# Four adapted layers on eight cores: another order of the opening loads, an earlier gather, and 52 warming products instead of 62

### What is the reference?

```python
# x: (8, 256, 1024); layer 0: W (1024, 1024), rank 16
x = x + (x @ W.T + b + (x @ A0[id0]) @ B0[id0] * 2.0)
# layer 1: gated feed-forward, 1024 -> 2752 -> 1024
gate = x @ W_gate.T + adapter;  up = x @ W_up.T + adapter
x = x + (silu(gate) * up) @ W_down.T + adapter
# layers 2 and 3: low-rank only
x = x + (x @ B2[id2].T) @ A2[id2].T
x = x + (x @ B3[id3].T) @ A3[id3].T
```

### Which lines change?

The queue of SyncE now loads the row ids first, then unit 0 whole, `x` in two halves, units 1, 2 and 3 whole, and then pairs of units (1 MB) from units 4 and 5 on, these without waiting for `x` to be split. ScalarE and VectorE split unit 0 in one piece, `x` in four equal parts after it, and unit 1 in three parts. GpSimd issues the `a0` gather after two of its memsets; the `b0` gather now waits until unit 0 is split, and the `agu` gather until `x` is. VectorE works out the row ids before its first split. There are 52 warming products where there were 62.

```diff
-EARLY = 3
+EARLY = 2
...
-X_PARTS = [(0, 1), (1, 3), (3, 5), (5, 8)]
-W_PARTS = [(0, 0, 2), (0, 2, 4), (0, 4, 6), (0, 6, 8), (1, 0, 4), (1, 4, 8), (2, 0, 8), (3, 0, 8)]
+X_PARTS = [(0, 2), (2, 4), (4, 6), (6, 8)]
+W_PARTS = [(0, 0, 8), (1, 0, 2), (1, 2, 5), (1, 5, 8), (2, 0, 8), (3, 0, 8)]
...
-WARM_UP = 62
+WARM_UP = 52
...
 SyncE:
-            for n, (u, a, b) in enumerate(W_PARTS):
-                c = slice(a * P, b * P)
-                sp.dma_start(raw_unit(u)[:, c], weights[u // 2][:, u % 2 * UNIT + a * P:u % 2 * UNIT + b * P]
-                             ).then_inc(first_in[n], 16)
-                if n == 0:
-                    load_x(0)
-                if n + 1 < len(X_PARTS):
-                    load_x(n + 1)
-            sp.wait_ge(x_split, len(X_PARTS))
-            for u in range(2 * EARLY - 2, 2 * EARLY):
+            sp.dma_start(ids_rule_sb[:], ids_rule).then_inc(ids_in, 16)
+            for u in range(2 * EARLY):
                 sp.dma_start(raw_unit(u), weights[u // 2][:, u % 2 * UNIT:(u % 2 + 1) * UNIT]
-                             ).then_inc(first_in[len(W_PARTS) + u % 2], 16)
+                             ).then_inc(first_in[u], 16)
+                if u == 0:
+                    for n in range(2):
+                        k = slice(n * KH // 2, (n + 1) * KH // 2)
+                        sp.dma_start(res[:, k, :], x[:, k, :]).then_inc(x_in[n], 16)
...
 GpSimd:
-            pool.dma_start(ids_rule_sb[:], ids_rule).then_inc(ids_in, 16)
             pool.dma_start(bias_mask_sb[:], bias_mask).then_inc(bias_mask_in, 16)
...
-            for t in (a_first[:, :, GRP:P], b_first[:], r_gate[:], r_up[:], bgu_f[:, FULL * P:NF * P], fold_rows[:],
-                      fold_low[:], ad_f[:, :, 0:GRP]):
+            for t in (a_first[:, :, GRP:P], b_first[:]):
+                nc.gpsimd.memset(t.bitcast(F32), 0.0).then_inc(zeroed, 1)
+            pool.wait_ge(rows_known, 1)
+            gather(G_A0, a0_raw[:], a0)
+            for t in (r_gate[:], r_up[:], bgu_f[:, FULL * P:NF * P], fold_rows[:], fold_low[:], ad_f[:, :, 0:GRP]):
                 nc.gpsimd.memset(t.bitcast(F32), 0.0).then_inc(zeroed, 1)
...
-            pool.wait_ge(rows_known, 1)
-            gather(G_A0, a0_raw[:], a0)
+            pool.wait_ge(split_done, split_count(0))
             gather(G_B0, b_raw[0:GRP], b0)
+            pool.wait_ge(x_split, len(X_PARTS))
             gather(G_AGU, agu_raw[:], agu)
...
 ScalarE (VectorE likewise; its find_rows() now comes ahead of the loop):
                 first_hi(n)
-                if n == 0:
-                    first_x_hi(0)
-                if n + 1 < len(X_PARTS):
-                    first_x_hi(n + 1)
+                if W_PARTS[n][2] == KH and W_PARTS[n][0] == 0:
+                    for part in range(len(X_PARTS)):
+                        act.wait_ge(x_in[2 * X_PARTS[part][0] // KH], 16)
+                        first_x_hi(part)
```

More of the change, by code:

```diff
@@ L182, in adapted_layers @@
         bias_mask_in = sem("bias_mask_in")
-        x_in = [sem(f"x_in{k}") for k in range(len(X_PARTS))]
-        first_in = [sem(f"first_in{n}") for n in range(len(W_PARTS) + 2)]
+        x_in = [sem(f"x_in{n}") for n in range(2)]
+        first_in = [sem(f"first_in{u}") for u in range(2 * EARLY)]
         raw_in = [sem(f"raw_in{s}") for s in range(RAWS)]
@@ L264, in _ @@
         def _(sp):
-            def load_x(n):
-                k = slice(*X_PARTS[n])
-                sp.dma_start(res[:, k, :], x[:, k, :]).then_inc(x_in[n], 16)
-            for n, (u, a, b) in enumerate(W_PARTS):
-                c = slice(a * P, b * P)
-                sp.dma_start(raw_unit(u)[:, c], weights[u // 2][:, u % 2 * UNIT + a * P:u % 2 * UNIT + b * P]
-                             ).then_inc(first_in[n], 16)
-                if n == 0:
-                    load_x(0)
-                if n + 1 < len(X_PARTS):
-                    load_x(n + 1)
-            sp.wait_ge(x_split, len(X_PARTS))
-            for u in range(2 * EARLY - 2, 2 * EARLY):
-                sp.dma_start(raw_unit(u), weights[u // 2][:, u % 2 * UNIT:(u % 2 + 1) * UNIT]
-                             ).then_inc(first_in[len(W_PARTS) + u % 2], 16)
+            sp.dma_start(ids_rule_sb[:], ids_rule).then_inc(ids_in, 16)
+            for u in range(2 * EARLY):
+                sp.dma_start(raw_unit(u), weights[u // 2][:, u % 2 * UNIT:(u % 2 + 1) * UNIT]
+                             ).then_inc(first_in[u], 16)
[3 more added lines that the diff above has]
+                        sp.dma_start(res[:, k, :], x[:, k, :]).then_inc(x_in[n], 16)
             for q in range(EARLY, N_LOADS):
@@ L425, in unit_hi @@
                 s, q = (u // 2) % RAWS, u // 2
[L426 to L429, removed]
+                act.wait_ge(raw_in[s], 16 * (q // RAWS + (s >= EARLY)))
                 if u == U_DT:
@@ L441, in first_hi @@
                 c = slice(a * P, b * P)
-                act.wait_ge(first_in[n], 16)
+                act.wait_ge(first_in[u], 16)
                 rounded(whi[:, u, c], raw_unit(u)[:, c]).then_inc(hi_done, 1)
@@ L500, in first_x_hi @@
                 k = slice(*X_PARTS[n])
-                act.wait_ge(x_in[n], 16)
                 rounded(xhi[:, k, :], res[:, k, :]).then_inc(x_hi, 1)
@@ L728, in find_rows @@
                 nc.vector.tensor_tensor(bgu_rows[:], bgu_rows[:], bgu_rule[:, 1, :], ALU.add).then_inc(rows_known, 1)
+            find_rows()
             for n in range(len(W_PARTS)):
@@ L733, in _ @@
                 first_lo(n)
[L734 to L738, removed]
+                if W_PARTS[n][2] == KH and W_PARTS[n][0] == 0:
+                    for part in range(len(X_PARTS)):
+                        first_x_lo(part)
             dve.wait_ge(bias_mask_in, 16)
```

### Where does the old version spend its time?

The page is one execution under the profiler, slowest core; times in us unless marked ns, Lnnn a source line. Parts: engine busy times, 40 slices in busy tenths (PEclk is TensorE's granted clock), DMA queues, the critical chain, the costliest instruction groups (busy, mean ns, idle before and its releaser), DMA issues.

```text
span 243.0 us, 3577 instructions; the slowest of 8 cores (242.2 to 243.0 us)
## 1 busy us (share of the span) xinstructions
PE 235.0 (97%) x1400; PEld 208.2 (86%) x1400; DVE 160.3 (66%) x250; ACT 129.9 (53%) x215; POOL 19.7 (8%) x35
## 2 busy tenths in 40 slices
PE   7999899999999999999999999999999999999990
PEld 7977789888888888888888888889988888888980
DVE  1636899789866687657888657866856665565221
ACT  3444673678755666545777547755744334333011
POOL 8500110003500100000300000000000000000000
PEclk9999999999999999999999999999999999999997
DMA  6899798339996755555696555555584557500005
GB/s 130 193 297 307 253 255 260 94 120 287 289 317 197 224 182 173 175 173 173 187 283 224 173 177 166 170 173 181 182 194 156 183 170 232 184 3 0 3 0 173
DMA packets 8624, 44.43 MB, mean 183 GB/s; under 512 B 1088, under 2 KB 1744, under 8 KB 4384
## 3 DMA queue, kind: packets, MB, share of 16 engines
q1 hardware_dynamic: 7344, 40.11, 54.1%
q0 software_dynamic: 1120, 3.84, 6.0%
q10 hardware_dynamic: 144, 0.26, 0.3%
HBM read 43.16 MB, written 1.05 MB: 182 GB/s over the span
## 4 chain that ended last, share of the span: by engine, by line
PE 86%; DMA 5%; SPq 3%; DVE 2%; ACT 1%; issue 1%; ACTq 0%
PE acc L800 78%; PE proj L800 8%; DMA raw<-in_weights 5%; SPq L271 2%; DVE wlo L562 1%; ACT whi L357 1%; SPq L267 1%; DVE b_first L571 1%; ACT res L552 0%; DVE r_uv L654 0%; ACT rows_hi L357 0%; DVE rows_sum L650 0%; ACTq L435 0%
## 5 line engine op out<-in xcount | busy, mean ns | idle before, releaser
L800 PE MATMUL acc<-x_both,whi 128*128 128x512 f32 (+1 forms) x400 | 136.6, 385 | 0.3 <-DVE wlo L562 0.3
L562 DVE TENSOR_TENSOR wlo<-raw,whi 128x1024 fp32r<-128x1024 f32 (+2 forms) x76 | 88.6, 1167 | 30.8 <-ACT whi L357 30.8
L800 PE MATMUL acc<-x_both,wlo 128*128 128x256 f32 x384 | 107.5, 280 | 0.0
L357 ACT ACTIVATE whi<-raw 128x1024 fp32r<-128x1024 f32 (+2 forms) x76 | 76.4, 1007 | 19.0 <-PE acc L800 13.4
L800 PEld LDWEIGHTS acc<-x_both,whi 128*128 128x128 f32 x400 | 73.9, 188 | 14.7 <-DVE wlo L562 1.4
L800 PEld LDWEIGHTS acc<-x_both,wlo 128*128 128x128 f32 x384 | 72.5, 189 | 1.3
L800 PE MATMUL acc<-act_both,whi 128*128 128x512 f32 (+1 forms) x189 | 59.6, 370 | 0.0
L800 PE MATMUL acc<-act_both,wlo 128*128 128x256 f32 x168 | 47.0, 280 | 0.0
L800 PEld LDWEIGHTS acc<-act_both,whi 128*128 128x128 f32 x189 | 34.1, 188 | 5.8
L800 PEld LDWEIGHTS acc<-act_both,wlo 128*128 128x128 f32 x168 | 31.7, 189 | 0.1
L357 ACT ACTIVATE x_both<-res 128x256 fp32r<-128x256 f32 (+2 forms) x20 | 9.2, 461 | 35.6 <-DVE res L677 16.7
(11 more groups left out here) (124 smaller groups left out, 163.5 us busy)
## 6 DMA issues: line engine op xcount, KB each, us to landing
raw<-in_weights SPq DMA_DIRECT2D x33, 1024.0 KB, 5.6
raw<-in_weights SPq DMA_DIRECT2D x4, 512.0 KB, 11.6
out_y<-res SPq DMA_DIRECT2D x3, 256.0 KB, 3.3
raw<-in_weights SPq DMA_DIRECT2D x4, 128.0 KB, 5.5
res<-in_x SPq DMA_DIRECT2D x2, 256.0 KB, 5.1
raw<-in_weights SPq DMA_DIRECT2D x2, 256.0 KB, 9.0
raw<-in_last_weights SPq DMA_DIRECT2D x1, 512.0 KB, 3.8
res<-in_x SPq DMA_DIRECT2D x1, 384.0 KB, 6.7
```

What stands on the lines that cost most here:

```text
L357: return nc.scalar.activation(dst, src, ACT.Copy, scale=scale)
L562: return nc.vector.tensor_tensor(dst, src, hi.bitcast(F32), ALU.subtract)
L800: return pe.matmul(dst, stationary, moving, start=start, stop=stop)
```

### How fast was the old version?

| what | value |
|---|---|
| median of 3 runs | 246.37 us (246.32 to 246.7) |
| the profiled execution | 244.81 us, span 243.0 us on the slowest core |
| TensorE busy | 235.0 us, 97% of the span |
| TensorE weight loads | 208.2 us, 86% |
| VectorE busy | 160.3 us, 66% |
| ScalarE busy | 129.9 us, 53% |
| GpSimd busy | 19.7 us, 8% |
| HBM traffic | 43.16 MB read, 1.05 MB written |
| chain that ended last | TensorE 86%, DMA 5%, SyncE's queue 3%, VectorE 2% |

### Faster or slower?

Change in run time: -0.31%.

| | before | after |
|---|---|---|
| median of 18 runs each | 246.03 us | 244.96 us |
| ratio of the times | | 0.9969, 95% interval 0.9954 to 0.9984 |
| first product on unit 4, mean of the cores | 26.5 us | 25.9 us |
| the same, latest core | 26.9 us | 27.6 us |
| TensorE's waits between the end of warming and unit 4, mean sum | 1.1 us | 1.6 us |

The change gains 0.31% of 246.0 us, or 0.8 us, by the ratio; between the two medians lie 1.1 us. The rows on unit 4, waits and clock are read from the timelines and stretches of all eight cores of one profiled execution. After unit 4's first product every core of both traces needs 215.3 to 217.2 us to its end, so nearly all that the change does is done by then.

What follows compares the result with a forecast made beforehand. TensorE was taken to set the time from its first real product on; an earlier start (1.1 us) and shorter opening waits (0.6 us) sum to 1.7 us, so 246.4 - 1.7 = 244.7 us, range 243.8 to 246.0.

Steps and rivals of the forecast that it cites:

- the start: Before the first real product: ten fewer warming products of 0.11 us gain 1.1 us, if data is split by about 10.4 us.
- The waits: TensorE's opening waits for weight splits, 0.7 and 0.3 us: earlier a0 and unit 3 remove 0.6 of 1.0 us.
- The rival: Opening stream no faster, second half of x and unit 1 after 12 us, 2.5 us idle: 247.0 us; slower, chance 0.06.

### Why was the prediction right in its direction and wrong in its largest step?

**The forecast.** It said 244.7 us from 246.4, a gain of 1.7 us; measured were 244.96 from 246.03 us, a gain of 0.8 us (ratio 0.9969, 0.9954 to 0.9984). The time lies in the range, faster was right, and the gain came out at half. One of its two terms was wrong outright, the other too small.

**The main cause.** The gain comes from the new loads and the new gathers together, and not from fewer warming products. With both, but with 62 warming products kept, the kernel took 244.11 us against 245.32 us for the kernel before (ratio 0.9951, 0.9932 to 0.997). Unit 4 (the fifth output tile of layer 0) starts there at 25.5 us instead of 26.5 us in the mean of the cores. The real products start no earlier (11.3 against 11.0 us); what shrinks is the time that TensorE loses between them. From its first real product to unit 4 a core that never stops takes 13.4 us; what it takes beyond that fell from 2.0 to 0.8 us in the mean. Neither part gains alone: the new loads with the old gathers were 1.57% slower than the kernel before, and the early `a0` gather with the old loads 1.29% slower. With the new loads alone the row ids are worked out behind a first part of `x` that comes later, the `a0` gather is issued at 10.0 instead of 8.4 us in the mean, and TensorE waits 1.9 to 3.6 us for it on every core. With the early `a0` gather alone, TensorE waits longer for the small pieces of `x` and unit 1 (1.3 us a core in the mean instead of 0.6 us, and up to 1.8 us at once), and four of eight cores then run a stretch at half the clock.

**The step that failed: the start.** The forecast gave 1.1 us for ten warming products of 0.11 us each, "if unit 0 and the first half of x are split by about 10.4 us", and held that 4 KB pieces would bring the first half of `x` by 7 to 8 us and the second by 9 to 10 us. Warming did end earlier, at 10.3 us instead of 11.7 us on the slowest cores of the two traces. But ScalarE could read unit 0 only at 6.3 to 8.0 us and the first half of `x` at 8.7 to 11.3 us, core by core, and the first real product came at 10.2 to 12.8 us (mean 11.4), against 10.3 to 11.5 us (mean 11.0) before. Seven of eight cores waited for `x` at that point or four steps later, for up to 2.2 us in one wait.

It was not that the stream was slow. In the mean of the cores it had moved 1.5, 1.6 and 1.7 MB by 9 us in the three traces with the new loads, and 1.3 to 1.4 MB in the five with the old ones (whose first pieces are of 1 to 3 KB a partition; the forecast took them for 1 and 2 KB). But the new order needs 1 MB before the first product, where the old one needed 256 KB, and that 1 MB could be read only after much more had been moved: when ScalarE read the first half of `x`, the stream had moved 1.5 to 2.1 MB, core by core. The forecast counted 1 MB as readable once about 1 MB had moved. Whether bytes that were asked for later moved beside it, or a finished load was seen late, is open.

The Trainium skill, in "Perfetto Trace Analysis", section "DMA Optimizations", says that larger DMAs use the memory's bandwidth better, and beside it that splitting them may let work start sooner. Both show here: with the larger pieces the stream had moved 1.5 MB by 9 us, against 1.3 MB before, and with 52 warming products the first real product came at 11.4 us with the larger pieces and at 9.6 us with the smaller ones.

**What the cut was worth.** No gain that could be measured. Cut on the kernel before alone, the ratio was 1.001 (0.9987 to 1.0033): at most 0.3 us gained. On the changed kernel the ratio was 0.9969 with the cut and 0.9951 without. On the kernel before the first real product came 1.4 us earlier with the cut, and the time lost between it and unit 4 rose from 2.0 to 3.9 us. On the changed kernel the first real product came no earlier at all, at 11.4 us with the cut and 11.3 us without.

**A cost that the forecast didn't have: the clock.** A longer wait can cost more than itself. On two of eight cores of the changed kernel, after waits of 2.1 and 1.9 us for `x`, the granted clock fell to 0.50, which is 1.2 instead of 2.4 GHz, and 1.72 us of full clock were lost on each. One of them starts unit 4 last of all, at 27.6 us, later than any core before (26.9 us). In that execution another core ended last, one held by the `b0` gather, but over all 18 executions of the changed kernel the slowest core had a mean granted clock below 0.990 in 15, and the cores below 0.990 took 243.2 us in the mean where the others took 241.4 us. With 62 warming products none of 96 cores in 12 executions lay below 0.990. In the eight traces no core lies below 0.990 without such a stretch. The metric is the slowest core, so this eats gain that the mean has. With the new loads alone seven of eight cores had such a stretch, and the 3.9 us lost there are waits and lower clock together.

The Trainium skill, in "TensorE: Matmul & The Clock Gate", section "Part 1: The HAM clock gate (the "warmup" mystery)", says that the half clock is the default, that activity releases it, and that the setting of this gate takes only these two values. On the two values the trace agrees: 0.50 or 1.00 once a stretch lies wholly on one side, as the 0.50 from 15 to 17 us.

**The waits.** The forecast gave 0.6 us for the waits of 1.0 us at unit splits, by way of an earlier `a0`. The way was right in part: ScalarE no longer waited for `a0` on any core of the changed kernel, where it had idled 2.1 us on the slowest core before, but an earlier `a0` with the old loads lost 1.3%. The size was too small. With the cut taken out of the sum, loads and gathers gained 1.2 us (245.32 to 244.11 us), and unit 4 came 1.0 us earlier. The 1.0 us of two listed waits was too small a base: the same core lost 2.0 us between its first real product and unit 4. A part stayed: on two of eight cores of the changed kernel ScalarE idles for `b0`, and the wait of 0.5 and 0.8 us at unit 4 follows from it. The wait for unit 0's split that was put ahead of the `b0` gather did not delay its issue in the mean (9.7 us in both traces), though it did on the slowest cores (10.6 against 8.7 us). What that gather would do without its wait in the changed kernel was not tried.

**The rival.** The forecast's way to a slower kernel was an opening stream no faster than before, the second half of `x` and unit 1 after 12 us, and 2.5 us of idling. It came about in part: the stream was faster, but `x` was late, unit 1 was read at 12.7 to 14.4 us, and up to 2.2 us were idled. It did not make the kernel slower, since the time lost between the first real product and unit 4 fell from 2.0 to 1.1 us.

### What carries over to other kernels?

Fewer warming products gain time only if the data for the real products is split by then, the first one's and that of the steps behind it, and on every core, not only on the one that a page of the profile shows; otherwise they turn busy time into idle time, which can bring the lower clock with it. Larger pieces moved more bytes by a given time here, and still the first product waited longer: ask how much has to land ahead of it, and don't take it for readable as soon as that many bytes have moved. Loads and the gathers beside them are one schedule: large pieces ahead of a late gather lost 1.6%, an early gather among small pieces lost 1.3%, and both together gained 0.5%. When a gather is tied to a semaphore, ask in which order of loads that semaphore comes early: with unit 0 loaded whole the wait left at most 0.8 us on two cores, and with it loaded in quarters TensorE stood still for up to 4.6 us (4.8 us with 52 warming products).

### What did the runs show of the hardware that was not expected?

- Waits of about 2 us in the opening were enough for a stretch at half the clock, and its size was nearly always the same: a loss of 1.70 to 1.72 us of full clock on two cores of the changed kernel, three with 52 products on the old one, and four with the early gather alone. One core of the run with the loads alone lost twice that, 3.42 us.
- The wait's length does not decide by itself. A core of the changed kernel waited 2.2 us and one of the old kernel with 52 products 2.0 us with the clock at 1.00 throughout, while a core with waits of 0.8 and 0.6 us fell to 0.50. What else decides is open.
- The slow first stretch of the stream goes with the ids at the head of the load queue, not with the size of the piece behind them. With the 15 KB of ids first, a core had moved 0.10 MB by 3 us in the mean, in each of the five traces that have them there, whether a piece of 128 KB or of 512 KB came next; with the ids on GpSimd's queue it was 0.17 to 0.21 MB, in the three others.
- Bytes moved are no measure of what can be read: when the first 1 MB of unit 0 and `x` could be read in the changed kernel, 1.5 to 2.1 MB had been moved.
